# One row list per expert with two unit tables of 13 and 26 units, in place of two lists per expert with two tables of 23

**Trace summary.** The page is one execution under the profiler, slowest core; times in us unless marked ns, Lnnn a source line. Parts: engine busy times, 40 slices in busy tenths (PEclk is TensorE's granted clock), DMA queues, the critical chain, the costliest instruction groups (busy, mean ns, idle before and its releaser), DMA issues.

```text
span 777.8 us, 20249 instructions
## 1 busy us (share of the span) xinstructions
PE 626.6 (81%) x6601; PEld 544.6 (70%) x6601; DVE 573.6 (74%) x1717; ACT 488.9 (63%) x994; POOL 492.7 (63%) x669
## 2 busy tenths in 40 slices
PE   2588988888898579999999999897789996778600
PEld 0367877777798468888888888786678885666500
DVE  4998988889874676779778797873585664777464
ACT  4675888778835666777777777564445553355514
POOL 6277777877763744636878777644667764666553
PEclk9699999999999689999999999899799998999955
DMA  6611111121125143443110000100223335221241
GB/s 185 182 18 21 22 22 24 20 24 20 20 36 196 79 165 147 174 168 129 34 37 18 30 24 18 56 24 33 76 73 107 101 98 150 59 74 56 66 112 54
DMA packets 115462, 57.40 MB, mean 74 GB/s; under 512 B 70960, under 2 KB 105968, under 8 KB 115376
## 3 DMA queue, kind: packets, MB, share of 16 engines
q1 hardware_dynamic: 105888, 26.49, 15.2%
q10 hardware_dynamic: 4496, 19.02, 6.3%
q0 software_dynamic: 4992, 10.76, 4.0%
HBM read 22.29 MB, written 33.96 MB: 72 GB/s over the span
## 4 chain that ended last, share of the span: by engine, by line
PE 43%; DVE 28%; issue 12%; ACT 7%; POOL 3%; DMA 3%; SPq 1%; DVEq 1%; ACTq 0%; POOLq 0%
PE PS L1176 12%; PE PS L975 5%; DVE PS L1866 5%; PE PS L1086 4%; PE PS L1096 3%; DVE W_raw L2170 2%; PE PS L1262 2%; PE PS L1279 2%; DVE bn L1822 2%; PE PS L1281 2%; PE PS L1280 2%; PE PS L1264 1%; PE PS L1263 1%; DMA W_raw<-in_L_ffn_W_dram 1%; DVE PS L1870 1%
## 5 line engine op out<-in xcount | busy, mean ns | idle before, releaser
L975 PE MATMUL PS<-prod,ident 128*128 128x144 f32 x1024 | 137.3, 294 | 22.0 <-DVE hctx L1846 21.9
L975 PEld LDWEIGHTS PS<-prod,ident 128*128 128x128 f32 x1024 | 131.5, 195 | 30.8 <-issue 24.9
L750 POOL TENSOR_TENSOR prod<-prod,v 128x2048 f32<-128x2048 f32 x32 | 117.5, 3672 | 33.1 <-ACT prod L1373 33.1
L1176 PE MATMUL PS<-W_raw 128*72 128x128 f32 x1024 | 128.1, 280 | 3.1 <-DVE att L2084 1.9
L870 POOL DMA_INDIRECT ys<-W_raw,ids x92 | 91.2, 991 | 60.1 <-ACT W_raw L1605 28.0
L1176 PEld LDWEIGHTS PS<-W_raw 128*72 128x72 f32 x1024 | 114.5, 146 | 8.5 <-issue 5.1
L2063 DVE TENSOR_REDUCE m<-PS 128x8 f32<-128x1024 f32 x64 | 77.9, 1218 | 43.9 <-PE PS L1096 43.9
L2170 DVE SCALAR_TENSOR_TENSOR W_raw<-PS,W_raw 128x512 f16<-128x512 f32 x92 | 60.7, 688 | 51.8 <-ACT W_raw L1595 51.8
L810 POOL DMA_INDIRECT xs<-Y,spot_u x64 | 63.6, 994 | 24.3 <-issue 14.2
L1866 DVE TENSOR_REDUCE PS<-pair_sq 128x128 f32<-128x1024 f32 x64 | 75.1, 1219 | 0.3
L1281 PE MATMUL PS<-W_lo,W_raw 128*128 x368 | 71.6, 223 | 0.0
(11 more groups left out here) (298 smaller groups left out, 1569.0 us busy)
## 6 DMA issues: line engine op xcount, KB each, us to landing
xs<-pad ACTq DMA_DIRECT2D x16, 1152.0 KB, 4.6
Y<-xs SPq DMA_DIRECT2D x46, 144.0 KB
W_raw<-ys SPq DMA_DIRECT2D x16, 256.0 KB, 5.0
W_raw<-in_L_ffn_W_dram SPq DMA_DIRECT2D x1, 2048.0 KB
shuffle<-hctx SPq DMA_DIRECT2D x32, 64.0 KB, 3.0
Y<-shuffle SPq DMA_DIRECT2D x32, 64.0 KB, 1.8
cs<-in_ctx_dram SPq DMA_DIRECT2D x8, 256.0 KB, 2.9
out_dram<-W_raw SPq DMA_DIRECT2D x8, 256.0 KB, 2.3
```

What stands on the lines that cost most here:

```text
L750: pool.tensor_tensor(rows[:, :, 0:D].rearrange("p t (d h) -> p t d h", d=HD), a.broadcast_to((P, H, HD, H)), v.broadcast_to((P, H, HD, H)) ...
L975: last = pe.matmul(PS[:, 6, 0:TC], ident[:], prod2[:, i % 2, TC * t:TC * (t + 1)], start=(t == 0), stop=(t == H - 1))
L1176: last = pe.matmul(PS[0:HO, 7, a * P:(a + 1) * P], v_frame[:, i % 2, a, HO * n:HO * (n + 1)], PT[:, i % 2, 8 * a + n, :], start=(n == 0), ...
```

**Old kernel.**

| | us |
|---|---|
| median of 3 runs | 783.32 (782.77 to 783.34) |
| the profiled execution's own time | 779.51 |
| its span in the profile | 777.8 |
| TensorE busy in the span (PE) | 626.6 (81%) |
| VectorE busy (DVE) | 573.6 (74%) |
| ScalarE busy (ACT) | 488.9 (63%) |
| GpSimd busy (POOL) | 492.7 (63%) |
| indirect posts of routed rows, L810, 64 of them, mean of one | 0.994 |

**Reference program.**

```python
logits = jnp.einsum('bsd,ed->bse', tgt, Wr) + br
top_v, top_i = jax.lax.top_k(logits, 2)
top_w = jax.nn.softmax(top_v, axis=-1)
...
h = jax.nn.relu(jnp.einsum('bsd,efd->bsef', tgt, W1) + b1)
o = jnp.einsum('bsef,edf->bsed', h, W2) + b2
tgt2 = jnp.einsum('bsed,bse->bsd', o, router_w)
x = _layernorm(x + _layer_norm(tgt + tgt2, gamma, beta))
```

**Change tried.** Each expert now has one list for all eight tiles. A first table of 13 units is made when five tiles are counted; it takes only units that are already full. A second table of 26 units is made after the last tile; it begins with what is left of the units that held rows of the first four tiles, so that all of those are within the first 23 units. The tiles' sums are interleaved at three units a tile, the loads of their rows are issued one tile per unit, and the second half of tile 3's norm is behind the loop. The last tile's eight posts are issued together behind the send of unit 3. `make_table` is `schedule` widened to two runs per expert.

```diff
-    GROUPS = ((0, 4), (4, T))
+    EARLY = 4
+    FULL = 5
     U = 2 * P
-    CAP = [NT * (end - first) for first, end in GROUPS]
-    NUS = [2 * NT * (end - first) // U + E - 1 for first, end in GROUPS]
-    NU = sum(NUS)
+    CAP = B * P
+    NU = 2 * NT * T // U + E - 1
+    FULL_UNITS = -(-(2 * NT * FULL - E * (U - 1)) // U)
+    NUS = (FULL_UNITS, NU - FULL_UNITS)
+    EARLY_UNITS = 2 * NT * EARLY // U + E - 1
...
-    FIRST_FINAL = NUS[0] + 5
+    FIRST_FINAL = EARLY_UNITS + 5
+    FINAL_STEP = 3
...
-            for t in range(GROUPS[0][1] - 2, GROUPS[0][1]):
+            for t in range(FULL - 2, FULL):
                 posted_by(sp, t)
             sp.wait_ge(tab_ready, 1)
...
             for j in range(NUS[0], NU):
                 load_unit(j)
-                if j == FIRST_FINAL:
-                    for n in range(NUS[0] - OD, NUS[0]):
+                if j == FIRST_FINAL + 4:
+                    for n in range(EARLY_UNITS - OD, EARLY_UNITS):
                         sent_by(sp, n)
-                    for t in range(4):
-                        load_rows(t)
-                if j >= FIRST_FINAL + 11 and (j - FIRST_FINAL - 11) % 4 == 0:
-                    store_tile((j - FIRST_FINAL - 11) // 4)
-            for t in range((NU - FIRST_FINAL - 12) // 4 + 1, 4):
+                if 0 <= j - FIRST_FINAL - 4 < EARLY:
+                    load_rows(j - FIRST_FINAL - 4)
+            for t in range(EARLY - 1):
                 store_tile(t)
             for n in range(NU - OD, NU):
                 sent_by(sp, n)
-            for t in range(4, T):
+            for t in range(4, T - 1):
                 load_rows(t)
+            store_tile(EARLY - 1)
+            load_rows(T - 1)
...
                 send(j)
-                if j == 5:
+                if j == 3:
                     number_rows(T - 1)
-                if 5 <= j < 5 + 2 * TB:
-                    post_rows(T - 1, (j - 5) // 2, (j - 5) % 2)
+                    for i in range(TB):
+                        for a in range(2):
+                            post_rows(T - 1, i, a)
...
-            def schedule(g):
+            def count_units(n, of, added):
+                dve.wait_ge(count_psum, n)
+                dve.tensor_scalar(of[:], PS[:, 6, 0:E], 1.0 / U, added - 0.5 + 0.5 / U, ALU.mult, ALU.add).then_inc(count_read, 1)
...
+            def make_table(g):
...
+                step(dve.tensor_tensor(pasts, numbers.unsqueeze(2).broadcast_to((P, n, 2 * E)), per_unit(ends[:]), ALU.is_ge))
...
+                dve.tensor_copy(unit_tab[:, 1, tab], own).then_inc(tab_ready, 1)
+            def schedule_full():
+                count_units(2, units, 0.0)
+                step(dve.tensor_tensor(lens[:, 0:E], units[:], seen[:], ALU.min))
...
+                make_table(0)
+                step(dve.tensor_scalar(done[:], starts[:], -1.0, float(NUS[0]), ALU.mult, ALU.add))
...
+                step(dve.tensor_tensor(reached[:], taken[:], seen[:], ALU.max))
+            def schedule_rest():
+                count_units(3, units, (U - 1.0) / U)
...
+                make_table(1)
...
-                if j == 2 and u == GROUPS[0][1] + 3:
-                    schedule(0)
+                if j == 2 and u == EARLY + 3:
+                    mark_seen()
+                if j == 2 and u == FULL + 3:
+                    schedule_full()
...
-                if j == 6:
-                    schedule(1)
+                if j == 5:
+                    schedule_rest()
```

More of the change, by code:

```diff
@@ L29, in decoder_layer @@
     A_POOL_STEPS = 16
-    GROUPS = ((0, 4), (4, T))
+    EARLY = 4
+    FULL = 5
     U = 2 * P
-    CAP = [NT * (end - first) for first, end in GROUPS]
-    BASE = [E * NT * first for first, end in GROUPS]
-    NUS = [2 * NT * (end - first) // U + E - 1 for first, end in GROUPS]
-    NU = sum(NUS)
+    CAP = B * P
[3 more added lines that the diff above has]
+    EARLY_UNITS = 2 * NT * EARLY // U + E - 1
     UNUSED = E * B * P
@@ L330, in decoder_layer @@
         mask16 = sb("mask16", [P, TB, E], BF16)
-        run_first = sb("run_first", [P, 2, E])
-        run16 = sb("run16", [P, 2, E], BF16)
+        run_first = sb("run_first", [P, E])
+        run16 = sb("run16", [P, E], BF16)
         picked = sb("picked", [P, E])
@@ L338, in decoder_layer @@
         identh = sb("identh", [P, P], F16)
-        unit_no = sb("unit_no", [P, NUS[0]])
+        unit_no = sb("unit_no", [P, NUS[1]])
+        expert_row = sb("expert_row", [P, E])
         units = sb("units", [P, E])
[L341 to L346, removed]
+        seen = sb("seen", [P, E])
+        taken = sb("taken", [P, E])
+        reached = sb("reached", [P, E])
+        lens = sb("lens", [P, 2 * E])
+        ends = sb("ends", [P, 2 * E])
+        starts = sb("starts", [P, 2 * E])
+        rows_from = sb("rows_from", [P, 2 * E])
+        shifts = sb("shifts", [P, 2 * E])
+        done = sb("done", [P, 2 * E])
+        past = sb("past", [P, NUS[1], 2 * E])
+        owner = sb("owner", [P, NUS[1]])
+        wrapped = sb("wrapped", [P, NUS[1]])
+        in_use = sb("in_use", [P, NUS[1]])
+        row_f = sb("row_f", [P, NUS[1]])
         unit_tab = sb("unit_tab", [P, 2, NU], I32)
@@ L512, in posted_by @@
             eng.wait_ge(posted[t % 2], 16 * 2 * TB * (t // 2 + 1))
[L514 to L520, removed]
         def need(eng, s, n):
@@ L678, in _ @@
             ch(pool.memset(b2_rows[:], 0.0))
-            for g in range(2):
-                ch(pool.iota(run_first[:, g, :], pattern=[[CAP[g] // P, E]], base=BASE[g] // P, channel_multiplier=0,
-                             allow_small_or_imprecise_dtypes=True))
+            ch(pool.iota(run_first[:], pattern=[[CAP // P, E]], base=0, channel_multiplier=0,
+                         allow_small_or_imprecise_dtypes=True))
+            ch(pool.iota(expert_row[:], pattern=[[CAP, E]], base=0, channel_multiplier=0,
+                         allow_small_or_imprecise_dtypes=True))
             ch.settle()
@@ L693, in _ @@
             pool.iota(unused_ids[:], pattern=[[U, NU], [P, 2]], base=2 * B * P, channel_multiplier=1).then_inc(route_consts, 1)
-            pool.iota(unit_no[:], pattern=[[1, NUS[0]]], base=0, channel_multiplier=0,
+            pool.iota(unit_no[:], pattern=[[1, NUS[1]]], base=0, channel_multiplier=0,
                       allow_small_or_imprecise_dtypes=True).then_inc(route_consts, 1)
@@ L899, in _ @@
                 send(j)
-                if j == 5:
+                if j == 3:
                     number_rows(T - 1)
-                if 5 <= j < 5 + 2 * TB:
-                    post_rows(T - 1, (j - 5) // 2, (j - 5) % 2)
[L904 to L907, removed]
+                    for i in range(TB):
+                        for a in range(2):
+                            post_rows(T - 1, i, a)
+                t, n = divmod(j - FIRST_FINAL + 1, FINAL_STEP)
+                if 0 <= t < EARLY and n == 0:
+                    center(t)
+                if 0 <= t < EARLY - 1 and n == 2:
+                    finish(t)
+            finish(EARLY - 1)
             center(4)
@@ L1053, in rank, with count @@
                     pe.matmul(ranks[:, i:TB, :], ones16[:], mask16[:, 0:TB - i, :], start=False, stop=False)
-                pe.matmul(ranks, ones16[:], run16[:, group_of(t), :].unsqueeze(1).broadcast_to((P, TB, E)),
+                pe.matmul(ranks, ones16[:], run16[:].unsqueeze(1).broadcast_to((P, TB, E)),
                           start=False, stop=True).then_inc(rank_psum, 1)
-            def count(g):
-                pe.wait_ge(run_ready, GROUPS[g][1])
-                pe.matmul(PS[:, 6, 0:E], ones16[:], run16[:, g, :], start=True, stop=True).then_inc(count_psum, 1)
+            def count(t):
+                pe.wait_ge(run_ready, t)
+                pe.matmul(PS[:, 6, 0:E], ones16[:], run16[:], start=True, stop=True).then_inc(count_psum, 1)
             def turn_rows(u):
@@ L1109, in route_step @@
                     elif j == 3:
+                        if u == FULL + 3:
+                            pe.wait_ge(count_read, 2)
                         rank(u - 3)
@@ L1139, in b_slot @@
                         pe.wait_ge(rank_read, u - 3)
-                    if j == 3 and u == GROUPS[0][1] + 3:
+                    if j == 3 and u == EARLY + 3:
                         pe.wait_ge(count_read, 1)
@@ L1192, in b_slot @@
                 route_step(j)
-                if j == 2 and u == GROUPS[0][1] + 3:
+                if j == 2 and u in (EARLY + 3, FULL + 3):
                     after(pe, qkv_copied, min(k + 1, B))
-                    count(0)
+                    count(u - 3)
                 half_outputs(0)
@@ L1293, in route_last @@
                     pe.wait_ge(rank_read, T)
-                    count(1)
+                    count(T)
             pe.wait_ge(tab_ready, 1)
@@ L1636, in _ @@
                     unit_out(j - 1)
-                t, n = divmod(j - FIRST_FINAL, 4)
-                if 0 <= t < 4 and n == 2:
```

(94 more changed lines are left out.)

**Outcome.** Run time went down by 4.6%.

The kernel takes 746.47 us (median of 4 runs, 742.28 to 747.63) against 783.05 us (median of 4) before: a ratio of 0.9541, 95% interval 0.9513 to 0.9569, so 33.7 to 38.1 us less. The forecast was 762 us, 755 to 768.

The account below looks back on a forecast made before the run. The prediction took the unit loop to be held up by VectorE's in-order work where the first four tiles are summed and normalised. Terms: -22.4 - 3.5 - 3 + 7 = -22 us, so 762 us; range 755 to 768.

Parts of the forecast that it names:

- seven undisturbed units: In the expert stage's unit loop: 46 units become 39, seven plain units at 3.2 us go, 22.4 us less.
- the half of tile 3's norm that left the loop: Half of tile 3's work leaves the unit loop for the wait ahead of the tail, about 3 us less.
- the stall at the row loads: At 640 to 660 us: loads of four tiles' rows, now spread over units 32 to 35, 3.5 us less.
- The tables: VectorE's steps for marks and two tables: estimated 14.5 us against 7.3, 7 us more, all on the chain at worst.
- The tail: The part behind the unit loop: stays as it is.
- The loop behind unit 28: Four tiles still cost 6.1 us each; seven plain units go, 22.4 us, and half of tile 3's work, about 3 us.
- The ways to be slower: Stall stays and tile spacing costs more, 768 us; unit 13's second table or posted rows over 45 us late, about 788.

**Why the time fell more than forecast.**

The main cause was forecast. The kernel became 36.6 us faster, 783.05 to 746.47 us (ratio 0.9541, interval 0.9513 to 0.9569), and most of it is the seven units that are gone, 46 to 39: from unit 28 to the last unit the loop took 75.75 us before and 48.63 us after, 27.1 us less. With four empty units put back at the end of the changed kernel, the loop grew by 14.6 us: 5.9 us for the first, which stands behind the sums of tile 3, and 2.9 us each for the other three. At that pace seven units with those sums are worth an estimated 5.9 + 6 x 2.9 = 23 us. The forecast was 22.4 us for seven undisturbed units at 3.2 us and 3 us for the half of tile 3's norm that left the loop, 25.4 us. What failed are the smaller terms, all to one side; the one most wrong is the stall at the row loads.

1. **The stall at the row loads: 3.5 us forecast, 8.0 us measured.** This is the step that failed most. In the old kernel the loads of four tiles' rows stood together behind the load of unit 28. The forecast sized what they cost by TensorE's idle time, 5.8 us in the 20 us from 640 to 660, and put only 3.5 us of it down to them, without a row for that share. The size stood in the distance from one unit's first rectification (ScalarE's first ReLU pass over the unit) to the next: 11.13 us from unit 27 to unit 28, where a plain unit takes 3.1. After the change it is 3.14. Two runs show the cause. With the eight row loads put back into their old place in the changed kernel, the distance is 10.4 us and the stretch from unit 0 to the end 7.4 us longer; with those loads four units later in the old kernel, still all together, it is 3.15 us and the kernel's ratio 0.9907 (0.9871 to 0.9942), without any change of lists or units. So this part of the gain needs nothing of the new layout.

   What SyncE did is told by its timeline in the kernel before:

```profile
616.83 9.83 SPq L587 DMA_DIRECT2D Y<-xs  x4
637.66 6.07 SPq L596 DMA_DIRECT2D W_raw<-ys  x8
644.54 12.23 SPq L587 DMA_DIRECT2D Y<-xs  x7
```

   It issued unit 28's load by 626.66 us and then nothing for 11.0 us, since the next instruction waited for the sends of unit 22, which GpSimd issued only at 633.34 and 634.62 us. The eight row loads took 6.07 us more, and only then came the load of unit 29, at 644.54 us. TensorE's timeline of the same kernel has the turning (transposing) of units 28 and 29, and the windows view the stretch behind it:

```profile
639.47 0.39 PE L1250 MATMUL PS<-identh,Y 128*128 128x128 f16 x4
...
648.66 0.61 PE L1250 MATMUL PS<-identh,Y 128*128 128x128 f16 x4 [5.83 <-DMA Y<-xs]
```

```profile
648.00:653.00 5.00, 4.34 (x36) 4.02 (x37) 0.76 (x3) 0.62 (x2) 0.00 (x0) 0.50 0.50 125
```

   Five units loaded ahead, 16 us at 3.2 us each, did not cover the 22.0 us from 626.66 to 648.66. The kernel has TensorE turn unit 29 ahead of unit 28's matmuls, so unit 28 came late although its own load had been issued in time. The whole 5.83 us of idle time waited for that load. And from 648 to 653 us the granted clock was 0.50, 1.2 GHz in place of 2.4: from the turning to the next first rectification it took 653.34 - 648.66 = 4.68 us, where one unit earlier it was 642.21 - 639.47 = 2.74. These 1.9 us count as busy, and with the 5.8 us make up the late unit's 8.0 but for 0.3 us.

   The Trainium skill's page "DMA: Bandwidth & Descriptors", in the section on the anatomy of one DMA, states that DMA engines don't wait on semaphores, the issuing sequencer does, ahead of dispatch; this trace agrees, with 11.0 us in which SyncE issued nothing. The section describes DMAs that GpSimd issues; here it is SyncE that issues them.

   After the change, unit 22's sends are issued at 638.67 and 639.94 us, SyncE waits only 0.4 us for them to land before the row loads, and it puts one unit load behind each pair:

```profile
599.97 44.70 SPq L591 DMA_DIRECT2D Y<-xs  x15
644.90 0.93 SPq L600 DMA_DIRECT2D W_raw<-ys  x2
647.51 0.40 SPq L591 DMA_DIRECT2D Y<-xs  x1
647.95 1.03 SPq L600 DMA_DIRECT2D W_raw<-ys  x2
```

2. **The tables: 7 us more forecast, 3.6 us measured.** The forecast put them at their worst, all of the added VectorE work on the chain. The first table did take longer, 5.7 us in place of 3.65, but the stretch from one tile's expert scores to the next that it left became 5.4 us shorter (31.55 against 36.92), and the stretch that it joined, up to unit 0, 6.8 us longer (47.77 against 41.00): 1.4 us in all. Two traces of the old layout (77.9 and 78.0 us for both stretches) and four of the new (79.2 to 79.4) agree on this. It is less than the table's own extra length of 2.1 us; moving a block of work is worth what both places lose and gain. TensorE's clock moved too: it was 0.91 before and 1.00 after from 474 to 511 us, 0.90 and 0.86 from 507 to 556; how much of the 1.4 us that is was not taken apart. Up to unit 27 the loop became 2.2 us longer, where 3.55 had been allowed for the second table. All of it lies within the first nine units (33.1 us before, 35.5 after), where both the second table and the last tile's eight posts were moved; no run parts the two.

3. **The tail: no change forecast, 2.2 us less measured**, from the last unit to the end (48.7 to 46.5 us). It repeats, with 48.4 to 48.7 us in two traces of the old layout and 46.3 to 46.5 in four of the new, but no run took it apart and its cause stays open.

4. **The loop behind unit 28: 25.4 us forecast, 27.1 measured.** The forecast kept each of the first four tiles' sums and norms at 6.1 us on top of its units. Spaced by three units in place of four they cost less: from tile to tile it is 15.35, 14.88 and 14.23 us, so less 3 x 3.2 us a tile adds 5.8, 5.3 and 4.6 us. That is some 2.6 us in sum, more than the 1.7 us that the forecast lacks; by this estimate the seven units and the half of tile 3's norm came to 24.5 us, and no run parts those two.

In sum -27.1 - 8.0 + 3.6 - 2.2 = -33.7 us, where the forecast had -25.4 - 3.5 + 7 = -22. The measured interval begins at 33.7 us. The medians' 36.6 us are not reached by these two traces, which are of a quick execution before and a long one after; a repeat of the changed kernel (ratio 0.9547, 0.9483 to 0.9611) does not narrow it. The ways to be slower did not appear: unit 13, the first that needs the second table and the last tile's rows, starts 3.1 us behind unit 12, so neither the table nor the eight posts issued together came late.

**What to carry to other kernels.**

Size a stall by the distance between repeated marks (11.13 against 3.14 us), not by an engine's idle time (5.8 us), which leaves out the work that a lower clock slowed. Where work moves from one step to another, price both steps: here a first table 2.1 us longer cost 1.4 us.

**What the runs showed of the hardware.**

The same program differed by some 6 us from one execution to another ahead of the part that was changed. Two traces of the changed kernel reach unit 0 at 555.3 and at 549.4 us, and from there to the end take 190.6 and 190.8 us. The difference is there before the first tile's expert scores, at 344.2 and 338.5 us. A part of it shows in the windows view of 230 to 290 us, between self-attention and cross-attention. In the first trace of the changed kernel:

```profile
230.00:290.00 60.00, 44.05 (x413) 39.27 (x412) 40.32 (x107) 33.97 (x68) 32.12 (x76) 0.83 0.38 135
```

and in its repeat:

```profile
230.00:290.00 60.00, 45.85 (x476) 40.20 (x474) 41.54 (x110) 36.16 (x73) 32.23 (x77) 0.89 0.43 154
```

A mean granted clock of 0.83 in place of 0.89 is, with 0.5 and 1 as its two levels, an estimated 60 x 2 x 0.06 = 7 us more at 1.2 GHz. All six traces kept, of five programs that differ little up to there, fall into these two groups: with 0.83 the first tile's scores start at 342.3 to 344.2 us, with 0.89 at 338.1 to 340.3 us. Whether the lower clock made that stretch longer or followed from it isn't shown.
